# Layer norm, recurrent attention and gated network on eight cores: the opening reordered, and the inverse root taken as a power on GpSimd

### Which function is being tuned?

```python
# x: (8, 4096, 1024) float32; one batch element per core
xn = (x - mean(x)) / sqrt(var(x) + 1e-5)             # over the 1024 channels

# attention: decaying scan over time, dense layer, 5-tap depthwise convolution
s_t = a * s_(t-1) + (1 - a) * xn_t                    # a = sigmoid(decay_logit)
att = S @ W.T + b + conv5(xn) + conv_b

# network: one factor per sequence, then three cycles
gf = sigmoid(gelu(gelu(mean_t(xn) @ g1) @ g2) @ g3)   # needs ALL 4096 tokens
out = xn
for _ in range(3):
    tf = sigmoid(gelu(gelu(gelu(out @ w1) @ w2) @ w3) @ w4)
    coupling = 0.1 + range * (0.7 * gf + 0.3 * tf - 0.5) * 2
    out = out + coupling * twist(out)                 # twist permutes four quarters of the channels
y = x + att * silu(out)
```

### Which lines change?

The ring has seven buffers, in a new order, with the two `sret` buffers among them. The loads of `w_ret_t` move behind the ring loads, into ring buffers, and their scaling and tile 0's attention with its evictions move from the opening into the loop's first pass. Tiles 0 and 1 are loaded plainly into `xn`, on the SyncE queue between the ring loads, and get the mean by an addition on VectorE. The statistics of the first group are written to DRAM and read back as `MR` for both tiles by the ScalarE queue; those of the other groups stay on the GpSimd queue, without waits between them. GpSimd computes (variance + eps) to the power -0.5 in place of ScalarE's root and VectorE's reciprocal. On TensorE, four z_sums come ahead of tile 0's network pass and the other twelve in one piece behind it. The diff, without declarations of semaphores:

```diff
--- before.py
+++ after.py
@@ -73,8 +73,6 @@
     place(("l2", 0, 0, 1), 3)
     place(("l3", 0, 0), 4)
     place(("l4", 0, 0), 5)
-    for d in range(4):
-        place(("a", 0, d), d)
     place("gz", 4)
     place("g1", 5)
     place("g2", 6)
@@ -93,6 +91,11 @@
             for j in range(4):
                 place(("u", k + 1, j), 2 * j)
                 place(("v", k + 1, j), 2 * j + 1)
+        if k == 0:
+            place(("a", 0, 0), 4)
+            place(("a", 0, 1), 5)
+            place(("a", 0, 2), 6)
+            place(("a", 0, 3), 7)
         place(("l2", k, 2, 0), 0)
         place(("l2", k, 2, 1), 1)
         if k + 1 < NT:
@@ -141,9 +144,10 @@
         bnst = sb("bnst", [P, 4, 2, 6], F32)
         stat = sb("stat", [P, NGRP, 32], F32)
         sd = sb("sd", [P, NB], F32)
+        mhalf = sb("mhalf", [P, 4], F32)
         mv = sb("mv", [P, 2, 8], F32)
-        mrT = [sb(f"mrT{i}", [P, 32], F32) for i in range(2)]
-        rm = sb("rm", [P, NB], F32)
+        mrT = sb("mrT", [P, NGRP, 32], F32)
+        rm = sd
         rmsum = sb("rmsum", [P, 1], F32)
         MR = [sb(f"MR{i}", [P, 2, TT], F32) for i in range(2)]
         xn = [sb(f"xn{i}", [P, NCH * TT], F32) for i in range(3)]
@@ -168,7 +172,8 @@
         pb = [e_(nc.psum_tensor(f"pb{i}", [P, 512], F32)) for i in range(8)]
 
         gw1b = pre[:].rearrange("p a b t -> p (a b t)").bitcast(BF16).rearrange("p (c m) -> p c m", c=NCH)
-        ring = [xr[0], xr[1], Zb, Gb, xn[2]]
+        ring = [xn[2], sv_[0], Gb, Zb, xr[0], xr[1], sv_[1]]
+        NR = len(ring)
         z_row = scanb[0:1].rearrange("p c t -> p (c t)")
 
         def ct(t):
...
@@ -262,51 +270,45 @@
             sync.dma_start(out=srb[:], in_=sr_h.broadcast_to([P, 4])).then_inc(s_small, 16)
 
             def ring_load(i):
-                if i >= 5:
-                    sync.wait_ge(s_z, i - 4)
-                sync.dma_start(out=bl(ring[i % 5]),
-                               in_=xr_h[2 * i:2 * i + 2].rearrange("b p f -> p b f")).then_inc(s_rl[i % 5], 16)
+                if i >= NR:
+                    sync.wait_ge(s_z, i - NR + 1)
+                sync.dma_start(out=bl(ring[i % NR]),
+                               in_=xr_h[2 * i:2 * i + 2].rearrange("b p f -> p b f")).then_inc(s_rl[i % NR], 16)
+
+            def first_x(k):
+                sync.dma_start(out=xn[k][:], in_=xt[k]).then_inc(s_xf[k], 16)
 
             def mean_spread(k):
 
-                sync.wait_ge(s_mr, 16 * (k + 1))
+                sync.wait_ge(s_mr[k % 2], 16 * (k // 2 + 1))
                 sync.dma_start(out=ct(xn[k % 3]),
                                in_=MR[k % 2][:, 0, :].unsqueeze(1).broadcast_to([P, NCH, TT])
                                ).then_inc(s_nm[k % 3], 16)
 
             def w_load(i):
-                if i >= 2:
-                    sync.wait_ge(s_wc, i - 1)
+
+                sync.wait_ge(s_z, i + 10)
                 sync.dma_start(
-                    out=bl(sv_[i % 2]),
-                    in_=wts_h[2 * P * i:2 * P * (i + 1)].rearrange("(c p) m -> p c m", p=P)).then_inc(s_wst[i % 2], 16)
+                    out=bl(ring[i + 2]),
+                    in_=wts_h[2 * P * i:2 * P * (i + 1)].rearrange("(c p) m -> p c m", p=P)).then_inc(s_wst[i], 16)
 
             def mr_load(k):
-                if k >= 2:
-                    sync.wait_ge(s_xn, k - 1)
-                sync.wait_ge(s_scr, 64 if k < 2 else 64 * NGRP)
+                sync.wait_ge(s_xn, k - 1)
+                sync.wait_ge(s_scr, 64 * (NGRP - 1))
                 sync.dma_start(out=MR[k % 2][:].rearrange("p s t -> p (s t)"),
-                               in_=scr[k * 512:(k + 1) * 512].partition_broadcast(P)).then_inc(s_mr, 16)
+                               in_=scr[k * 512:(k + 1) * 512].partition_broadcast(P)).then_inc(s_mr[k % 2], 16)
 
             ring_load(0)
+            first_x(0)
             ring_load(1)
             ring_load(2)
             ring_load(3)
-            w_load(0)
             ring_load(4)
-            w_load(1)
-            mr_load(0)
-            mean_spread(0)
-            ring_load(5)
-            mr_load(1)
-            mean_spread(1)
-            ring_load(6)
-            ring_load(7)
-            w_load(2)
-            ring_load(8)
-            w_load(3)
-            for i in range(9, NT):
+            first_x(1)
+            for i in range(5, NT):
                 ring_load(i)
+            for i in range(4):
+                w_load(i)
             for k in range(NT + 1):
                 if k + 2 < NT:
                     mr_load(k + 2)
@@ -328,6 +330,17 @@
             pool.dma_start(out=w3b[:], in_=w3_h.rearrange("(c p) m -> p c m", p=P)).then_inc(s_w3, 16)
             pool.dma_start(out=gw1b, in_=g1_h.rearrange("(c p) m -> p c m", p=P)).then_inc(s_g1, 16)
             pool.dma_start(out=gw2b[:], in_=g2_h.rearrange("(c p) m -> p c m", p=P)).then_inc(s_g2, 16)
+
+            def inverse_root(g):
+                pool.wait_ge(s_ve, g + 1)
+                pool.tensor_tensor(out=stat[:, g, 0:8].rearrange("p (t s b) -> p t s b", t=2, s=2)[:, :, 1, :],
+                                   in0=sd[:, 4 * g:4 * g + 4].rearrange("p (t b) -> p t b", t=2),
+                                   in1=mhalf[:].rearrange("p (t b) -> p t b", t=2), op=ALU.pow).then_inc(s_r, 1)
+
+            pool.memset(mhalf[:], -0.5).then_inc(s_mh, 1)
+            pool.wait_ge(s_mh, 1)
+            inverse_root(0)
+            inverse_root(1)
             pool.wait_ge(s_small, 32)
             for i in range(40):
                 d = pool.affine_select(
@@ -353,24 +366,21 @@
             pool.memset(xnb[0][:, :, 0:2], 0.0)
             def add_x(k):
 
-                pool.wait_ge(s_nm[k % 3], 16 * (k // 3 + 1))
+                pool.wait_ge(s_nm[k % 3], 16 * ((k - 2) // 3 + 1))
                 pool.dma_start(out=xn[k % 3][:], in_=xt[k], accum_op=ALU.add).then_inc(s_x[k % 3], 16)
 
             def add_residual(k):
                 pool.wait_ge(s_fin, k + 1)
                 pool.dma_start(out=xr[k % 2][:], in_=xt[k], accum_op=ALU.add).then_inc(s_xa[k % 2], 16)
 
-            for g in range(NGRP):
+            for g in range(1, NGRP):
+                if g >= 2:
+                    inverse_root(g)
                 pool.wait_ge(s_mrT, g + 1)
-                if g >= 1:
-                    pool.wait_ge(s_scr, 64 * g)
                 for i in range(4):
                     dst = scr[g * 1024:(g + 1) * 1024].rearrange("(j i q) -> i j q", i=4, q=32)
-                    pool.dma_start(out=dst[i], in_=mrT[g % 2][32 * i:32 * i + 8, :]).then_inc(s_scr, 16)
-                if g == 0:
-                    add_x(0)
-                    add_x(1)
-                if g == 2:
+                    pool.dma_start(out=dst[i], in_=mrT[32 * i:32 * i + 8, g, :]).then_inc(s_scr, 16)
+                if g == 3:
                     halo(0)
             for k in range(NT):
                 if k + 2 < NT:
@@ -390,10 +400,6 @@
                 b, before, _ = slot[key]
                 act.wait_ge(s_full[b], before + 1)
                 return pb[b]
-
-            def root(g):
-                act.wait_ge(s_ve, g + 1)
-                act.activation(out=sd[:, 4 * g:4 * g + 4], in_=sd[:, 4 * g:4 * g + 4], func=AF.Sqrt).then_inc(s_sq, 1)
 
             def cast_x(k):
                 act.wait_ge(s_xn, k + 1)
@@ -460,29 +466,25 @@
                     act.wait_ge(s_fin, k)
                 act.activation(out=Gb[:], in_=Zb[:], func=AF.Silu).then_inc(s_tg, 1)
 
-            root(0)
-            root(1)
-            root(2)
+            act.wait_ge(s_mrT, 1)
+            for i in range(4):
+                dst = scr[0:1024].rearrange("(j i q) -> i j q", i=4, q=32)
+                act.dma_start(out=dst[i], in_=mrT[32 * i:32 * i + 8, 0, :]).then_inc(s_scr0, 16)
+            act.wait_ge(s_scr0, 64)
+            for k in range(2):
+                act.dma_start(out=MR[k][:].rearrange("p s t -> p (s t)"),
+                              in_=scr[k * 512:(k + 1) * 512].partition_broadcast(P)).then_inc(s_mr[k], 16)
             cast_x(0)
-            root(3)
             act.wait_ge(s_set, 1)
             for j in range(4):
                 gelu_u(0, j)
                 keep_uv(0, j)
-            cast_x(1)
-            root(4)
             gelu2(0, 0, 0)
             gelu2(0, 0, 1)
             gelu3(0, 0)
             tanh_k(0, 0)
+            cast_x(1)
             cast_scan(0)
-            root(5)
-            evict(0, 0)
-            evict(0, 1)
-            root(6)
-            evict(0, 2)
-            evict(0, 3)
-            root(7)
             bank = filled("g1")
             for m in range(4):
                 a = act.activation(out=gch1b[:, m:m + 1], in_=bank[:, m:m + 1], func=AF.Gelu,
@@ -524,6 +526,9 @@
                     gelu_pre(k, 2, j)
                     if k + 1 < NT:
                         keep_uv(k + 1, j)
+                if k == 0:
+                    for d in range(4):
+                        evict(0, d)
```

(85 more changed lines are left out.)

### Where does the old version spend its time?

One profiled execution on the slowest core, in us unless ns is written; L12 is line 12 of the kernel. 1 busy time (PEld: TensorE's weight loads), 2 busy tenths in 40 slices (PEclk: granted clock), 3 DMA queues, 4 the chain that ended last, 5 costly groups with the idle time before them and its releaser, 6 DMA issues.

```text
span 865.6 us, 16562 instructions; the slowest of 8 cores (855.9 to 865.6 us)
## 1 busy us (share of the span) xinstructions
PE 714.5 (83%) x5916; PEld 570.3 (66%) x5916; DVE 582.5 (67%) x908; ACT 543.0 (63%) x1078; POOL 90.2 (10%) x145
## 2 busy tenths in 40 slices
PE   0303489949999999999999999999999999999730
PEld 0000154327888888888888888888888888888620
DVE  3303456235687878687787878787878786876862
ACT  1000054025787869697978878787878696979631
POOL 6001110200001011010101010101010110100000
PEclk9956799968999999999999999999999999999965
DMA  8989465140044444445354444454444444431233
GB/s 195 254 127 266 126 216 179 57 114 1 1 98 111 98 111 100 110 98 149 70 148 84 131 94 136 104 128 109 101 111 98 111 99 111 98 98 32 68 97 97
DMA packets 36863, 98.13 MB, mean 113 GB/s; under 512 B 2992, under 2 KB 22448, under 8 KB 30640
## 3 DMA queue, kind: packets, MB, share of 16 engines
q0 software_dynamic: 9808, 38.31, 24.6%
q1 hardware_dynamic: 26976, 58.77, 20.5%
HBM read 68.20 MB, written 16.81 MB: 98 GB/s over the span
## 4 chain that ended last, share of the span: by engine, by line
PE 71%; DMA 11%; ACT 6%; DVE 5%; issue 4%; SPq 0%; ACTq 0%; POOL 0%; DVEq 0%; POOLq 0%
PE pb L817 20%; PE pb L847 13%; PE pb L793 10%; PE pb L805 10%; PE pb L850 8%; PE pb L827 5%; PE pb L782 4%; DMA Gb<-x_n 4%; DMA scr_stats<-mrT 3%; DMA xn<-x_n 2%; DVE bnst L562 1%; PE pb L835 1%; DMA Zb<-x_n 1%; ACT h L426 1%; DMA xr<-x_n 1%
## 5 line engine op out<-in xcount | busy, mean ns | idle before, releaser
L817 PE MATMUL pb<-h,w2b 128*128 128x256 bf16 x1536 | 181.3, 277 | 18.2 <-ACT h L426 16.5
L817 PEld LDWEIGHTS pb<-h,w2b 128*128 128x128 bf16 x1536 | 150.5, 99 | 44.6 <-issue 25.6
L426 ACT ACTIVATE h<-pre,svec_s 128x256 bf16<-128x256 f32 x256 | 116.1, 522 | 48.8 <-DVE pre L647 45.2
L847 PE MATMUL pb<-svb,wtsb 128*128 128x256 bf16 x1024 | 132.7, 273 | 1.8 <-issue 1.1
L793 PE MATMUL pb<-xnb,w1b 128*128 128x256 bf16 x1024 | 123.0, 271 | 0.0
L847 PEld LDWEIGHTS pb<-svb,wtsb 128*128 128x128 bf16 x1024 | 98.9, 98 | 17.5 <-issue 6.1
L793 PEld LDWEIGHTS pb<-xnb,w1b 128*128 128x128 bf16 x1024 | 98.8, 97 | 14.7 <-issue 1.0
L629 DVE TENSOR_SCALAR tk<-tk,c1col,c0col 128x256 f32<-128x256 f32 x48 | 19.7, 411 | 126.4 <-ACT tk L444 126.2
L433 ACT ACTIVATE h<-pb,svec_s 128x256 bf16<-128x256 f32 x192 | 78.5, 470 | 37.0 <-PE pb L817 35.2
L850 PE MATMUL pb<-xnb,diag 128*128 128x256 bf16 x640 | 91.0, 272 | 0.0
L805 PE MATMUL pb<-xnb,w1b 128*128 128x256 bf16 x512 | 87.2, 271 | 0.0
(11 more groups left out here) (102 smaller groups left out, 964.3 us busy)
## 6 DMA issues: line engine op xcount, KB each, us to landing
xn<-MR SPq DMA_DIRECT2D x16, 1024.0 KB, 5.0
xn<-x_t POOLq DMA_DIRECT2D x16, 1024.0 KB, 9.2
xr<-x_t POOLq DMA_DIRECT2D x16, 1024.0 KB, 8.8
y_t<-xr SPq DMA_DIRECT2D x16, 1024.0 KB, 4.3
xr<-x_n SPq DMA_DIRECT2D x7, 1024.0 KB, 9.7
sret<-w_ret_t SPq DMA_DIRECT2D x4, 1024.0 KB, 22.2
MR<-scr_stats SPq DMA_DIRECT2D x16, 256.0 KB, 5.1
Zb<-x_n SPq DMA_DIRECT2D x3, 1024.0 KB, 12.1
```

What stands on the lines that cost most here:

```text
L426: act.activation(out=h1[0][:, 2 * j + m, :], in_=pre[:, n % 4, m, :], func=AF.Gelu, bias=svec[:, SV_B1 + 2 * j + m:SV_B1 + 2 * j + m + 1]) ...
L817: i = pe.matmul(out=bank[:, m * TT:(m + 1) * TT], lhsT=w2b[:, cc, e * P:(e + 1) * P], rhs=h1[c == 0][:, cc, :], start=(cc == 0), stop=(cc ...
L847: pe.matmul(out=o, lhsT=wtsb[:, c, e * P:(e + 1) * P], rhs=svb[:, c, :], start=(c == 0), stop=False)
```

### What were the times without the change?

| What | Value |
|---|---|
| Time before, median of 3 runs | 865.32 us (864.52 to 866.58) |
| Profiled execution, span of the slowest core | 865.6 us |
| Spans of the eight cores | 855.9 to 865.6 us |
| Busy share PE, DVE, ACT, POOL | 83%, 67%, 63%, 10% |
| First coupling (`c0col`) computed | at 188.37 us |
| PE busy from 0 to 100 us | 18.55 us |
| PE busy from 250 to 800 us | 539.57 of 550 us |
| First layer of tile 0 on PE (lines 793, 805) | 106.79 to 121.0 us |
| Layers 2 to 4 of tile 0 (lines 817, 827, 835) | 130.48 to 137.65 us |

### Faster or slower?

Faster: a run takes 5.2% less time than it did.

The kernel after the change took 821.44 us (median; 820.97 to 821.54) beside 865.95 us for the kernel before on the same chip: ratio 0.9477, 95% interval 0.9456 to 0.9498. The forecast was 818 us, in a range of 804 to 836. Times are medians of executions at the usual clock: one of four of the new path in the old order (897.1 us) and two of thirteen of the kernel before (973.8 and 984.7 us) ran slower, with a lower granted clock on one die, and are left out.

The account below looks back on a forecast made before the run. The loop was taken as bound by TensorE (539.57 of 550 us busy), the opening by waits. Coupling 58 us earlier, less 11 for attention, gives 47; 865 less 47 is 818 us, range 804 to 836.

Parts of the forecast that it names:

- The late write: Opening: first statistics, written at 36 us, land 23.2 us later behind the weights on GpSimd's queue; the broadcast takes 3.9 more.
- MR at 36 to 40 us, tile 0 cast at 50: Opening after the change: first statistics at about 28 us, MR at 36 to 40, tile 0 normalised and cast at about 50.
- Layers 2 to 4 done at 76, z_sums at 118: TensorE, opening: first layer 14 us plus a few, layers 2 to 4 7 us, to 76; twelve z_sums 42 us, to 118.
- the other way: Small transfers on ScalarE's queue still land late, network pass 30 us later, half-clock z_sums near 5 us: about 867 us; slower 0.03.
- A tail of 11 us to the coupling: End of the opening: 11 us from the z_sums to the coupling, as before (177.5 to 188.4); coupling at about 130 us.
- Attention given back in the loop, 11.4 us: Loop: tile 0's attention, eight blocks of 0.87 and 0.55 us, costs 11.4 us on TensorE, which has hardly any idle time.
- The scaling of `w_ret_t`: Loop's first pass: the scaling moved there, 5.5 us of VectorE, hides under layers of TensorE.
- Loads stalled by a full ring: Opening before the change: after the late statistics and broadcast, loads stalled by a full ring hold back the rest; no size given.

### Why was the prediction right, and where a step was not?

**The main cause.** Tile 0's network pass starts 53 us earlier (54.1 us, not 106.8), as two hold-ups go at once: the first statistics' way to `MR`, and the queueing behind later groups' statistics. Neither is enough. In medians: old path and old order 865.5 us (866.0 beside the changed kernel); new path (first statistics written and read by ScalarE's queue, plain loads of tiles 0 and 1) with the old order (ring, root, z_sums and attention as before) 858.3; old path with the new order 862.2; both new 821.4. Alone they give 7.2 and 3.3 us, together 44.5. With the new path alone tile 0 was normalised at 69.7 and its first layer started at 94.0 us, behind z_sums 4 and 5; with the new order alone the weights ran beside loads that no longer stopped, the write took 48.5 us, and the first layer started at 98.4 us. Single parts, each undone in the kernel after: the first statistics written by GpSimd's queue behind the weights, 855.1 us (33.6 slower); two more z_sums ahead of tile 0's first layer, 833.3 us (11.8 slower, 10.1 by the ratios to the kernel before on each chip); a ring of five, 822.6 us (1.1 slower).

**The late write (right).** It was said that the statistics stand behind the weights on GpSimd's queue for 23.2 us and would not on ScalarE's. On ScalarE's queue they took 7.3 us. The profile after lists that queue by itself (q10, 352 packets, 0.53 MB). "DMA: Bandwidth & Descriptors" in the Trainium skill, section "Queues, rings and completion order", says that each DMA engine takes turns between the queues that have work for it. By that rule a write on a queue of its own need not wait for what other queues issued earlier; the trace agrees, with 7.3 us beside running loads. Put back behind the weights the write took 50.5 us, and it was the weights and not the queue: with the weights landed, GpSimd's queue wrote later groups' statistics in 2.8 to 6.0 us. The same page's section "Issuing engines are not separate DMA queues" says that issuing from several engines at once saves only the sequencer's time for the issue. For the latency of a small transfer the measurement says otherwise, with 33.6 us of the kernel's time.

**MR at 36 to 40 us, tile 0 cast at 50 (too early by 7 or more, and by 4 us).** The read into `MR` was sized by the 3.9 us that it took while SyncE's loads had stopped. Among running loads it took 11.5 us, and the write 7.3, so MR came at 47.2 and the cast ended at 54.0. The forecast let VectorE wait for the second group's statistics; in fact they were done and it waited 5.9 us for MR.

**Layers 2 to 4 done at 76, z_sums at 118 (3 us late, passed on).** They ended at 79.1 and 121.2 us. The twelve z_sums took 42.08 us where 42 were forecast: they were bound by TensorE, and the loads kept up. On the two cores whose granted clock read 0.98 and more from 70 us on they took 41.30 us. What was said of the other way, that a z_sum at half clock takes near 5 us, was too low: its matmuls started 0.86 us apart at the lower level and 0.43 at the full one, so all eight would take about 6.8 us (an estimate).

**A tail of 11 us to the coupling (2 us too long).** From the last z_sum to `c0col` it took 8.6 us. Without the square root ScalarE keeps its table, so the 1.28 us table load ahead of the Gelu of `gch1b` is gone; and the 16 small matmuls behind the copy of the z row took 1.99 and not 2.94 us. This made good most of the late MR: the coupling came at 129.8 us, forecast 130. That the two agree so well is luck: the forecast's own terms (118 and 11) add up to 129, and of the two errors one, 3.2 us late, covered the other, 2.4 us short.

**Attention given back in the loop, 11.4 us (right).** From the coupling to the store of tile 0 it took 11.5 us more than before (97.5 and 86.0 us), and to the thirteenth store still 11.5. TensorE was busy for 49.35 of the 50 us from 150 to 200 us, so work moved in is paid in full. With twelve thirteenths of tile 0's attention left out the kernel took 808.8 us, 12.6 less, of which 2.3 lie ahead of the coupling. The whole part behind the coupling grew by 12.9 us; the 1.4 us beyond the attention arise behind the thirteenth store, and their cause stays open. The scaling of `w_ret_t` ran from 135.6 to about 141 us, and no instruction is seen to wait for it: it hid as forecast.

**Loads stalled by a full ring (wrong for two loads, right for the next).** The prediction named the full ring as what held the loads back in the opening. For load 5 that is wrong: its buffer was free by about 38 us and the load went out at 64.15 us, because SyncE's queue stood before an MR load that waited for the statistics. Load 6, free from 41.9 us, stood until 77.14 us in the same way behind the second tile's MR load and spread. For load 7 it is right: it went out at 82.75 us, as soon as the third z_sum had ended, and the fourth group's statistics waited for it until 94.93 us. With the new path in the old order load 5 too went out only as the first z_sum ended, at 43.84 us. In the new kernel a ring of five costs 1.1 us, since four z_sums free their buffers before the network pass. Seven buffers in the old order were not run, so what they are worth there stays open. The sum did not depend on this step, but whoever had acted on it alone would have left two loads standing.

**Not seen:** that the terms do not add. The prediction followed one path through the new kernel and came out 3.4 us low; it could not have said what either half is worth.

**Not separated.** In both runs with one half undone SyncE's loads no longer stood behind the MR load, so that hold-up has no run of its own. Nor has the power in place of the root: the traces show 1.04 us for it, against 0.20 us for the root and 0.17 for the reciprocal, and six table loads of 1.28 us on ScalarE gone, between 19.8 and 184.2 us.

### What carries over to other kernels?

Give a small transfer that others wait for a queue that has no bulk ahead of it, and look at what stands behind its wait in each engine's program order: a blocked issue can stop loads that need nothing from it. When several in-order engines hold each other up, changing one hold-up shows little, and tried one at a time the halves here give 0.9% and 0.4%, where both give 5.2%. Work moved out of an idle opening into a loop bound by TensorE is paid at full price, so the place gained must be worth more.

### What did the runs show of the hardware?

- A write of 4 KB on a queue with weights ahead of it took 23.2 us while the other queue issued no further loads, and 50.5 us while they ran; on a queue of its own among the same loads, 7.3 us; on the first queue again with the weights landed, 2.8 to 6.0 us.
- Work on GpSimd slows beside VectorE. The 40 masks of the diagonals took 18.24 us where VectorE was adding, multiplying and scanning beside them, and 9.86 us in the run with the late write, where VectorE was all but idle. The power on 128x4 numbers took 1.04 us, and 3.08 us when it began beside an addition of 128x2048. The timeline of GpSimd after the change:

```profile
40.01 1.01 POOL L336 TENSOR_TENSOR stat<-sd,mhalf 128x4 f32<-128x4 f32 x1 [13.54 <-DVE sd L576]
40.99 18.24 POOL L346 TENSOR_SCALAR_AFFINE_SELECT diag<-svec_s 128x128 bf16<-128x128 f32 x40
...
64.47 3.08 POOL L336 TENSOR_TENSOR stat<-sd,mhalf 128x4 f32<-128x4 f32 x1 [3.14 <-DVE sd L576]
```

  The addition ran from 64.35 to 66.64 us, so the power ended about 1 us behind it. "SBUF — State Buffer" in the Trainium skill, section "Who interferes with whom", says that a VectorE instruction with two SBUF inputs contends with a GpSimd instruction that reads SBUF, and that the port pair they share is an exclusive lock, where the order of issue decides who is held. The trace agrees for the power: it began 0.12 us behind the addition and took 3.08 us. Here it lay beside the critical path; with six z_sums ahead it lay on it, with 3.09 us.
- TensorE's clock fell to its lower level (1.2 of 2.4 GHz) after waits of a few us: the mean granted clock was 0.70 from 40 to 50 us and 0.66 from 50 to 60 us, behind waits of 4.7 us for the inverse root and 3.6 us for the cast. The z_sum behind the first wait took 5.93 us, the next one 3.60; the first 16 matmuls behind the second took 3.57 us, the next 16 of that line 1.76. But it also fell without a wait: with TensorE busy for all of 60 to 70 us, six of the eight cores of this execution show 0.71 to 0.88 from 70 to 80 us (the two others 0.98), and layer 2 took 4.21 us where it took 3.51 at full clock. In the run with a ring of five all eight show 1.00 there. The cause stays open.
